# Rounding for the split stacks of two attentions moved from GpSimd to ScalarE, with VectorE reading PSUM

## The edit

ACT now writes, straight from PSUM, the rounded value in the quarters with low parts and zero in the others: its scale is the column `islow` (1 or 0), its bias the column `lowbias` (the bias times `islow`), and its output type is `fp32r`. DVE reads the same PSUM bank again, adds the bias, and subtracts what ACT wrote. POOL's 16 roundings in each attention are gone. PE's wait for a free bank is now on DVE (`_st`), no longer on ACT (`_x`). The queries' factor 1/4 moves into the head mask `mask2`. POOL makes `islow` and `lowbias` where it made `neglo` and `qbias`.

```diff
-            link(pool.memset(neglo[:, :], 0.0))
+            link(pool.memset(islow[:, :], 0.0))
             for q in (1, 3):
-                link(pool.memset(neglo[32 * q:32 * q + 32, 0:1], -1.0))
-            pool.memset(neglo[64:128, 1:2], -1.0).then_inc(S("neglo_ready"), 1)
-            pool.wait_ge(*at("neglo_ready", 1))
+                link(pool.memset(islow[32 * q:32 * q + 32, 0:1], 1.0))
+            pool.memset(islow[64:128, 1:2], 1.0).then_inc(S("islow_ready"), 1)
+            pool.wait_ge(*at("islow_ready", 1))
...
-            def round_parts(name):
-
-                for u in range(16):
-                    pool.wait_ge(*at(f"{name}_x", u + 1))
-                    copy(pT[:, 4 + u % 4, :].bitcast(F32R), pT[:, u % 4, :]).then_inc(S(f"{name}_xh"), 1)
-                    pool.wait_ge(*at(f"{name}_xh", u + 1))
-
             root("g", 0, gv[:, :], grs[:, :], 1)
             pool.wait_ge(*at("first_in", 16))
-            for layer, name in enumerate(("n0_q_b", "n1_q_b")):
-                k = VEC[name][0]
-                pool.tensor_scalar(qbias[:, layer, :], vcols[:, k:k + 4], HD8 ** -0.5, 0.0,
-                                   ALU.mult, ALU.add).then_inc(S("q_bias"), 1)
-            link(pool.memset(mask2[:, :], 1.0))
+            for a in range(2):
+                pool.tensor_scalar(lowbias[:, :, a, :], vcols[:, 0:16].rearrange("p (l a k) -> p l a k", l=2, a=2)[:, :, a, :],
+                                   islow[:, a:a + 1], 0.0, ALU.mult, ALU.add).then_inc(S("low_bias"), 1)
+                pool.wait_ge(*at("low_bias", a + 1))
+            link(pool.memset(mask2[:, :], HD8 ** -0.5))
...
-            round_parts("n0")
             small_consts()
             split_stacks("n0")
...
-            round_parts("n1")
             pool.wait_ge(*at("kv_high", 1))
...
-            def stack_parts(name, layer):
+            def stack_highs(name, layer):
 
                 for u in range(16):
                     act.wait_ge(*at(f"{name}_st_ps", u + 1))
                     if u >= 4:
                         act.wait_ge(*at(f"{name}_st", u - 3))
-                    k = u // 4
-                    bias = qbias[:, layer, k:k + 1] if u % 2 else col(f"{name}_k_b", k)
-                    act.activation(pT[:, u % 4, :], ps[:, u % 4, :], ACT.Identity, bias=bias,
-                                   scale=HD8 ** -0.5 if u % 2 else 1.0).then_inc(S(f"{name}_x"), 1)
-
-            act.wait_ge(*at("first_in", 16))
-            act.wait_ge(*at("q_bias", 2))
-            stack_parts("n0", 0)
+                    k, a = u // 4, 1 - u % 2
+                    act.activation(pT[:, u % 4, :].bitcast(F32R), ps[:, u % 4, :], ACT.Identity,
+                                   bias=lowbias[:, layer, a, k:k + 1], scale=islow[:, a:a + 1]).then_inc(S(f"{name}_xh"), 1)
+
+            act.wait_ge(*at("islow_ready", 1))
+            act.wait_ge(*at("low_bias", 2))
+            stack_highs("n0", 0)
...
                     if u >= 4:
-                        pe.wait_ge(*at(f"{name}_x", u - 3))
+                        pe.wait_ge(*at(f"{name}_st", u - 3))
...
-            pe.wait_ge(*at("n0_x", 16))
+            pe.wait_ge(*at("n0_st", 16))
             values("n0_v_ps", (0, 1), nT, w0[:, 2, :], P)
-            pe.wait_ge(*at("n0_st", 16))
...
-            pe.wait_ge(*at("n1_x", 16))
+            pe.wait_ge(*at("n1_st", 16))
             values("l1_v_ps", (0, 1), cT, w1[:, 5, :], P)
...
-                    dve.scalar_tensor_tensor(dst[:, g, HALF * i:HALF * i + HALF], pT[:, 4 + v % 4, :],
-                                             neglo[:, 1 - v % 2:2 - v % 2], pT[:, v % 4, :],
-                                             ALU.mult, ALU.add).then_inc(S(f"{name}_st"), 1)
+                    dve.scalar_tensor_tensor(dst[:, g, HALF * i:HALF * i + HALF], ps[:, v % 4, :],
+                                             col(f"{name}_q_b" if v % 2 else f"{name}_k_b", g), pT[:, v % 4, :],
+                                             ALU.add, ALU.subtract).then_inc(S(f"{name}_st"), 1)
```

More of the change, by code:

```diff
@@ L106 @@
     "stack_ps": [("n0_st_ps", 16), ("n1_st_ps", 16)],
-    "stack_parts": [("n0_x", 16), ("n1_x", 16)],
     "stack_rounded": [("n0_xh", 16), ("n1_xh", 16)],
@@ L184, in build @@
         mask2 = sb("mask2", [P, 2])
-        neglo = sb("neglo", [P, 2])
+        islow = sb("islow", [P, 2])
+        lowbias = sb("lowbias", [P, 2, 2, 4])
         mask4 = sb("mask4", [P, NH4])
         tril8 = sb("tril8", [P, E, E])
-        qbias = sb("qbias", [P, 2, 4])
         nhalf = sb("nhalf", [P, 8])
@@ L692, in _ @@
             evac2(cT, (4, 5), "l1_vp_ps", "l1_vp", col("L1_conv_bv_proj"))
-            stack_parts("n1", 1)
+            stack_highs("n1", 1)
             act.wait_ge(*at("kvpad_ready", 2))
@@ L1383, in stack_lows @@
                     dve.wait_ge(*at(f"{name}_xh", v + 1))
-                    dve.scalar_tensor_tensor(dst[:, g, HALF * i:HALF * i + HALF], pT[:, 4 + v % 4, :],
-                                             neglo[:, 1 - v % 2:2 - v % 2], pT[:, v % 4, :],
-                                             ALU.mult, ALU.add).then_inc(S(f"{name}_st"), 1)
+                    dve.scalar_tensor_tensor(dst[:, g, HALF * i:HALF * i + HALF], ps[:, v % 4, :],
+                                             col(f"{name}_q_b" if v % 2 else f"{name}_k_b", g), pT[:, v % 4, :],
+                                             ALU.add, ALU.subtract).then_inc(S(f"{name}_st"), 1)
             dve.wait_ge(*at("first_in", 16))
-            dve.wait_ge(*at("neglo_ready", 1))
             stack_lows("n0")
```

## The computation

```python
x = x + L0_conv(_gn(x))      # neighbourhood attention, 7x7 window, bias table
x = x + L1_conv(_gn(x))      # routed attention between 8 patches, plus a 5x5 convolution
t = t + L2_attn(_ln_t(t));  t = t + L2_ffn(_ln_t(t))
t = t + L3_attn(_ln_t(t));  t = t + L3_ffn(_ln_t(t))
```

## Baseline

| | us |
|---|---|
| median of 3 runs | 573.33 |
| lowest and highest run | 571.92 and 594.5 |
| span of the profiled execution | 585.8 |
| PE, DVE, ACT, POOL busy in it | 491.7, 367.5, 252.2, 156.4 |

### Profiler output for the unedited kernel

One profiled execution on the slowest core, in us unless ns is written; L12 is line 12 of the kernel. 1 busy time (PEld: TensorE's weight loads), 2 busy tenths in 40 slices (PEclk: granted clock), 3 DMA queues, 4 the chain that ended last, 5 costly groups with the idle time before them and its releaser, 6 DMA issues.

```text
span 585.8 us, 10147 instructions
## 1 busy us (share of the span) xinstructions
PE 491.7 (84%) x3756; PEld 379.3 (65%) x3756; DVE 367.5 (63%) x893; ACT 252.2 (43%) x471; POOL 156.4 (27%) x191
## 2 busy tenths in 40 slices
PE   5968886678699999996478599999995999965994
PEld 4256665431677777774267579999995476754883
DVE  3999997547797897896666753223226323547466
ACT  0737774426155555563055374554330311320431
POOL 7872142019542222322331411112004000021000
PEclk9979997969699999999699588999997656975999
DMA  7000000000000000042000001111111000000001
GB/s 270 2 2 2 1 2 1 1 1 1 2 1 1 3 1 2 2 187 102 0 1 2 18 1 36 37 37 37 37 46 45 0 1 0 2 1 1 0 1 36
DMA packets 4681, 13.49 MB, mean 23 GB/s; under 512 B 466, under 2 KB 1562, under 8 KB 4250
## 3 DMA queue, kind: packets, MB, share of 16 engines
q1 hardware_dynamic: 4634, 12.86, 6.5%
HBM read 12.34 MB, written 0.52 MB: 22 GB/s over the span
## 4 chain that ended last, share of the span: by engine, by line
PE 63%; DVE 23%; issue 5%; ACT 4%; POOL 3%; DMA 1%; POOLq 0%; DVEq 0%; ACTq 0%
PE ps L834 53%; PE ps L839 8%; DVE arena L1455 3%; DVE fw L1384 2%; DVE tabs L1335 2%; DVE arena L1384 1%; DVE kr L1384 1%; DVE pT L1420 1%; DVE st L1319 1%; POOL pT L448 1%; POOL rstd L430 1%; DVE tabs L1361 1%; PE ps L926 1%; DVE oK L1429 1%; ACT arena L725 1%
## 5 line engine op out<-in xcount | busy, mean ns | idle before, releaser
L834 PE MATMUL ps<-kr,qr 128*128 128x512 f32 (+2 forms) x368 | 120.9, 436 | 17.3 <-DVE vaug L1402 9.9
L834 PEld LDWEIGHTS ps<-kr,qr 128*128 128x128 f32 x368 | 73.5, 207 | 36.3 <-issue 17.1
L839 PE MATMUL ps<-ident,arena 128*128 128x128 f32 x538 | 88.6, 287 | 7.5 <-DVE pT L1420 6.5
L839 PEld LDWEIGHTS ps<-ident,arena 128*128 128x128 f32 x538 | 68.7, 148 | 22.8 <-ACT arena L684 6.8
L760 ACT ACTIVATE arena<-ps,first 128x512 f32<-128x512 f32 x64 | 42.7, 689 | 40.2 <-PE ps L834 40.1
L834 PEld LDWEIGHTS ps<-fw,arena 128*128 128x128 f32 x512 | 58.7, 193 | 0.7
L1682 DVE SCALAR_TENSOR_TENSOR aK<-ps,cw,aK 128x128 f32<-128x128 f32 x64 | 18.0, 344 | 65.2 <-PE ps L834 65.2
L834 PE MATMUL ps<-fw,arena 128*128 128x128 f32 x512 | 58.6, 276 | 0.0
L656 ACT ACTIVATE pT<-ps 128x512 f32<-128x512 f32 (+2 forms) x64 | 33.8, 529 | 55.2 <-PE ps L839 55.2
L430 POOL TENSOR_TENSOR rstd<-ve,nhalf 128x4 f32<-128x4 f32 x14 | 14.3, 1024 | 137.0 <-DVE ve L1328 136.8
L708 ACT ACTIVATE arena<-ps,nmx 128x512 f32<-128x512 f32 x64 | 42.6, 688 | 18.7 <-DVE nmx L1560 18.5
(11 more groups left out here) (256 smaller groups left out, 896.0 us busy)
## 6 DMA issues: line engine op xcount, KB each, us to landing
fw<-in_m_w_dram SPq DMA_DIRECT2D x2, 2048.0 KB, 10.9
fw<-in_m_w_dram SPq DMA_DIRECT2D x16, 256.0 KB, 3.0
convw<-in_convw_dram SPq DMA_DIRECT2D x1, 1600.0 KB, 11.4
rows<-in_rows_dram SPq DMA_DIRECT2D x1, 584.0 KB, 7.1
xT<-in_xT_dram SPq DMA_DIRECT2D x1, 512.0 KB, 3.5
out_dram<-aK SPq DMA_DIRECT2D x2, 256.0 KB, 2.3
w<-in_w_dram SPq DMA_DIRECT2D x1, 448.0 KB, 7.9
late<-in_late_dram SPq DMA_DIRECT2D x1, 360.0 KB, 11.8
```

The source lines that it names most:

```text
L834: return pe.matmul(dst, lhsT, rhs, start=start, stop=stop, skip_group_check=True)
L839: ins = pe.transpose(ps[0:rows, bank, cols * j:cols * j + cols], src, ident[0:cols, 0:cols])
```

## Measured

The kernel now needs 1.7% less time.

The changed kernel takes 564.6 us (median; 562.4 in its profiled execution, whose span is 560.6), against 573.3 for the kernel before. The ratio of comparable runs is 0.983, with a 95% interval of 0.980 to 0.985, which is 8.4 to 11.2 us less, just under 2% at most. Another set of runs on another chip gave 0.982 (0.980 to 0.985). The forecast was 7.8 us less and 565.5.

The account below looks back on a forecast made before the run. The prediction took POOL and DVE together to bound both stack stages. Gains of 2.1 (first attention), 4.8 (second) and 0.9 (clock) sum to 7.8 us, so 573.33 becomes 565.5, range 558.5 to 572.

Parts of the forecast that it names:

- The path: Both stack stages: the pair POOL and DVE is the path, and PE and ACT wait for it.
- n0: First attention: first score at 37.0 instead of 39.24, PE's bias products late next; 2.1 us gained, bounds 1.0 and 2.3.
- the term of n1: Second attention: stack 8.2 us earlier, partly lost to POOL's two large instructions; first score 4.8 us earlier.
- What a unit costs: Stack units after the change: DVE 0.74, ACT 0.78, PE 0.86 us and slowest; PE's new wait on DVE does not bite.
- without any block the score would come at 144.9 + 4.17: Second attention, behind the stack: 4.99 us less 0.82 for the blocked copy, giving a first score at 149.1.
- a first score of n1 near 151: Sign in the profile: second attention's first score near 151, being 153.3 less the first attention's 2.1.
- PE's values and turnings: Second attention, behind DVE's last unit: 6.7 us at half clock, PE ready between 149 and 151.6.
- Clock: First scores of the second attention: PE's half-clock time partly comes back, 0.9 us, bounds -0.5 and 2.0.
- A: Rival, second attention: copies slip past POOL, 6.6 us there, 10.5 in all, total 562.8; chance 0.22.
- B: Rival, both stages: clock stays low as long, n0 gives only 1, 5.3 us or less, 569; chance 0.22 with D.
- C: Rival, both stacks: ACT and DVE take turns reading PSUM, 1.48 us a unit, slower at 583.6; chance 0.06.
- D: Rival, stacks: ACT's new form takes over 1.0 us and replaces POOL as the slow step, 570; chance 0.22 with B.

Follow-up runs that it names:

- pool_rounds_psum: The changed kernel with POOL's rounding put back as a step between ACT and DVE, DVE reading PSUM and one SBUF tensor; ratio 0.990 to the kernel before.
- short_bias: The changed kernel with only 4 of 16 columns of the second bias product computed in the first attention, executed once; first score there 1.12 us earlier.
- kv_qr_early: kv_on_pool with POOL also making the first query tile by groups during the stack; ACT's first unit to first score 19.51 us, no ratio.
- kv_on_pool: The changed kernel with POOL making `kv_high` and `kv_low` during the second attention's stack, `kv_high` in another buffer; ratio 0.980 to the kernel before.
- act_gather: kv_qr_early with ACT making the first tile's four key copies, registers loaded while it waits; ratio 0.978 to the kernel before.

## Afterwards

### Why the prediction was right

**The path.** That POOL and DVE set both stages and that the removed rounding comes off the path was right. The gain arrived almost whole: of n0's 2.34 the pipeline of n0 kept 0.42, and from the first score of n1 (-8.92) to the pT copies nothing was lost. Set against the forecast's terms, 2.1 + 4.8 + 0.9 = 7.8, the profile has 1.92 + 6.03 + 0.97 = 8.92. The forecast of 7.8 lies just under the measured interval, mostly by the term of n1.

**What a unit costs.** DVE 0.74 was forecast and 0.748 measured, ACT 0.78 and 0.778, PE 0.86 and 0.86. The second column operand of ACT costs 0.09 (0.778 against 0.688). The Trainium skill ("ScalarE: Activation LUTs", section "What ACT_TABLE_LOAD costs") has about 93 ns for it, and the trace agrees. PE kept its 0.86 a unit and never waited for DVE to free a bank (its values waited 1.81 for DVE's last unit of n1, the row at 141.75, as forecast), and pool_rounds_psum shows that the point from which it would was near: with a third holder of the bank PE did wait.

**n0.** 2.1 forecast, 2.34 measured, the first score at 36.90 for 37.0; what became late, PE's bias products, is shown by short_bias. 0.22 of the 2.34 is PE's own stack, over at 28.43 for 28.65. In other profiles of the same code the first score came at up to 38.0, a gain of 1.3.

**n1.** The stack ended 14.50 behind ACT's first unit; 14.9 was forecast. Behind it 8.4 was forecast and 7.62 measured, in the order forecast: first copy behind `kv_low`, then `qr`, then the other three copies. The step that was mis-sized is that of those three: 1.5 forecast, 0.95 measured, because their registers had been loaded during the wait. The step that was wrong is the one next to it, "without any block the score would come at 144.9 + 4.17": I took off 0.82 for the blocked copy, and kv_qr_early shows that with no block at all the time behind the stack is 5.0, as before. The conclusion drawn from it, that the two POOL instructions cost some 3.4 us, is 2.6 us by kv_on_pool. The sign that was named, a first score of n1 near 151, came at 149.22.

One obstacle was too large: PE's values and turnings were put at 6.7 us, at half clock, and so ready 4.1 to 6.7 behind the stack. They took 3.77 at a granted clock of 1.00 and were ready 3.9 behind it, so PE was not near the path here. In act_gather, with the rest out of the way, it is these 3.7 that remain.

**Clock.** 0.9 was forecast as coming back at n1's first scores. The clock did come back sooner there: 3.4 us near half clock instead of 5.3. But the time did not. The stretch to the first pT copy is 10.32 in both, so the mechanism of this term failed: POOL's second `qr` and a DVE copy held up by it end it, not PE (the last section has the rows). Instead 1.0 us came ahead of the stack, in n1's first products. The size was right by chance and the place was wrong. The bound of 2.0 is not borne out either.

**Rivals.** A: the copies did not slip past POOL. B: n0 gave 2.34 and not 1, n1 6.03 and not 4.3. C: DVE and ACT read PSUM side by side at 0.75 and 0.78. D: ACT's new form costs 0.09 more and no more.

### What to carry to other kernels

Before you take work off an engine, ask whether the two hold each other up when both read SBUF: here one SBUF operand of DVE turned into a PSUM operand was worth 5.2 of the 8.4 us of the two stages, even with POOL's work left in place. When a stage becomes shorter, look at what used to run beside it without harm; POOL's two large instructions were moved onto DVE's copies by the speed-up itself and took 2.6 us. Price an indexed copy by the distance between two starts, register work included, and not by its duration.

### What the runs showed of the hardware

**The same work at two clocks.** The fourth attention, windows of before and then of after (length, busy of PE, PEld, DVE, ACT, POOL, granted clock):

```profile
461.00:507.00 46.00, 46.00 (x170) 30.18 (x169) 16.60 (x34) 12.13 (x17) 0.00 (x0) 0.63 0.00 1
```

```profile
451.00:482.00 31.00, 30.18 (x174) 20.40 (x173) 17.07 (x34) 11.90 (x17) 0.00 (x0) 1.00 0.01 1
```

The row maxima on DVE in this stage span 45.3 us in the profile of before and 30.4 in that of after, with the same instructions. The one has PE at the lower level (1.2 GHz) for most of it (0.63 on average), the other at 2.4 GHz throughout, and PE is busy for 46.00 of 46.00 and 30.18 of 31.00 us. The profiles of kv_qr_early (449.8 to 495.1) and act_gather (447.7 to 493.1) have the long one too, and that of kv_on_pool the short one (450.5 to 480.9), so it comes and goes with the same work; what decides it was not tried. It is about what the profile of before has above its median. That is 14 us and not 12.5, since a span is some 1.8 shorter than the time of its execution (560.6 and 562.4).

**Idle time before a start.** The first 10 us of n1's scores, in after, in kv_on_pool and in act_gather:

```profile
149.22:159.54 10.32, 9.75 (x37) 7.48 (x38) 8.63 (x14) 3.44 (x5) 4.88 (x8) 0.83 0.00 0
```

```profile
148.40:156.83 8.43, 7.97 (x36) 6.13 (x36) 7.63 (x13) 3.33 (x5) 4.10 (x6) 1.00 0.00 0
```

```profile
145.53:155.13 9.60, 8.24 (x40) 6.33 (x38) 8.85 (x14) 3.44 (x5) 4.87 (x8) 1.00 0.00 0
```

PE was idle 3.70 us ahead of the first, 1.08 ahead of the second and not at all ahead of the third. Behind the 3.70 the clock fell as the scores began; in the other two it stayed up.

**What this clock was worth.** Less than the lengths suggest, since the third, at full clock as well, is only 0.7 shorter than the first. What sets the pace here is POOL's second `qr` and the DVE copy beside it, in before and then in after:

```profile
163.16 1.90 POOL L494 TENSOR_TENSOR qr<-fw,mask 128x1024 fp32r<-128x1024 f32 x1
163.59 1.75 DVE L1492 CAST kr<-arena 128x512 fp32r x1
```

```profile
154.24 1.90 POOL L486 TENSOR_TENSOR qr<-fw,mask 128x1024 fp32r<-128x1024 f32 x1
154.40 2.02 DVE L1479 CAST kr<-arena 128x512 fp32r x1
```

In both, `qr` starts 5.02 behind the first score and the copy ends 7.20 behind it, though the clock came back 1.9 us sooner in after. In both, and in act_gather, DVE had taken three row maxima before that copy. In kv_on_pool it had taken four, and its first pT copy came 1.9 us sooner behind the first score; but its `qr` starts at the same 5.03, and the next one, which waits for a whole tile of scores, at 160.08 against 161.01 in after, 0.93 earlier, where the first pT copy was 2.71 earlier. So most of what the full clock gave there was gone one tile later. This is read from rows and was not tried by itself.

kv_on_pool's end is only a little earlier than after's (spans 560.0 and 560.6), because its stage began later: n1's first products start at 120.05 instead of 119.19 and take 8.85 instead of 7.91, at a granted clock of 0.73 instead of 0.81, so that ACT's first unit came at 128.90 instead of 127.10. So 1.8 of the 2.61 us are lost ahead of the stage. That a gain in one place moves where the low clock falls in another fits these rows; it was not tested by itself.
